# A wide feed-forward layer's second square product by Strassen's seven products of quarters

### What does this kernel compute?

```python
def _L1_ffn_ref(x, w1_w, w1_s, w2_w, w2_s, h1_w, h1_s, h2_w, h2_s, w3_w, w3_s):
    D_IN, D_HID = (256, 1024)
    def _tlin(x, w, s):
        return jnp.einsum('bsi,oi->bso', x, w) * s
    h = jax.nn.silu(_tlin(x, w1_w, w1_s)) * _tlin(x, w2_w, w2_s)
    h = jax.nn.gelu(_tlin(h, h1_w, h1_s), approximate=False)
    h = jax.nn.gelu(_tlin(h, h2_w, h2_s), approximate=False)
    return _tlin(h, w3_w, w3_s)
...
    x = x + jnp.tanh(g_ffn[1]) * _L1_ffn_ref(_layernorm(x, axis=-1), ...)
```

### Which lines change?

The second square layer (weights h2) is no longer done as 8 x 8 chunk products. Its weights are cut in quarters (output chunks m and m + 4, input chunks k and k + 4), and its activations too (input chunks, and tokens in halves of 256, HQ). Seven products of quarters take the place of eight. GpSimd makes four sums of weight quarters once, in group 0 (`weight_sums`). VectorE makes the sums of the activations' quarters out of the first layer's Gelu (`quarters_split`), ScalarE the high f16 parts of all seven blocks, VectorE the low ones. TensorE gathers what may be summed in PSUM there (`first_products`, `last_products`), ScalarE copies one product out of PSUM, and VectorE adds the rest (`first_sums`, `last_sums`). The first square layer keeps its matmuls, in the order of output chunks 0, 4, 1, 5, 2, 6, 3, 7. The maximum of the high parts goes; ScalarE takes sums of squares instead. GpSimd's and VectorE's share of the panels' rounding moves in part to ScalarE, the number of panels checked in each group is 5, 13, 13, 13, and the last layer (w3) takes its input chunks in another order.

The diff, cut to its core:

```diff
-NCHK = 11
+CHECKED = (0, 5, 18, 31, 44)
+CHUNKS = (0, 4, 1, 5, 2, 6, 3, 7)
+ORDER = (*range(8), *(8 + 2 * m + q for m in CHUNKS for q in range(2)), *(24 + 2 * m + q for m in CHUNKS for q in range(2)),
+         *range(40, 44))
+BY_ACT = (*range(8, 20), *range(24, 40))
+BY_DVE = (*range(8), *range(20, 24), *range(40, 44))
...
+            def weight_sums(m):
+                top, low_ = 3 * FK + 2 * m, 3 * FK + 2 * (m + 4)
+                for w in (top, top + 1, low_, low_ + 1):
+                    rounded(eng, ORDER.index(w))
+                own(eng.tensor_tensor(Ws[:, 0, m, :], panel(low_), panel(low_ + 1), ALU.add))
+                own(eng.tensor_tensor(Ws[:, 2, m, :], panel(top), panel(low_), ALU.subtract))
+                own.done()
+                own(eng.tensor_tensor(Ws[:, 1, m, :], Ws[:, 0, m, :], panel(top), ALU.subtract))
+                own.done()
+                eng.tensor_tensor(Ws[:, 3, m, :], panel(top + 1), Ws[:, 1, m, :], ALU.subtract).then_inc(pool_ws, 1)
...
                 root(2, g + 1)
+                if g == 0:
+                    weight_sums(0)
                 add_row(g + 1)
+                if g == 0:
+                    for m in range(1, 4):
+                        weight_sums(m)
                 root(3, g + 1)
...
+            def quarters_split(g, s, more):
+                p, m = s // 2, s // 2 + 4 * (s % 2)
+                q = quarters[p % 2]
+                def low_blocks(n, to, of):
+                    eng.wait_ge(q_hh[n], 4 * g + p + 1)
+                    eng.scalar_tensor_tensor(Hl[:, p, to, :], q[:, of, :], HALF_SCALE, Hh[:, p, to, :],
+                                             ALU.mult, ALU.subtract).then_inc(q_hl[n], 1)
+                eng.wait_ge(f_act[m], base(g, 2) + 3)
+                if s % 2 == 0:
+                    eng.tensor_tensor(q[:, 1, :], q[:, 2, :], q[:, 0, :], ALU.subtract).then_inc(q_t1, 1)
+                else:
+                    eng.wait_ge(q_t1, 4 * g + p + 1)
+                    eng.tensor_tensor(q[:, 3:5, :], q[:, 6:7, :].to_broadcast([P, 2, HQ]), q[:, 1:3, :],
+                                      ALU.subtract).then_inc(q_t23, 1)
+                    eng.wait_ge(q_t23, 4 * g + p + 1)
+                    eng.tensor_tensor(q[:, 7, :], q[:, 5, :], q[:, 3, :], ALU.subtract).then_inc(q_t4, 1)
+                if g == 0:
+                    round_panel(20 + s if s < 4 else 36 + s)
+                elif s < 7:
+                    check_panel()
+                if s % 2 == 0:
+                    low_blocks(0, slice(0, 2), slice(0, 2))
+                else:
+                    low_blocks(1, slice(2, 4), slice(3, 5))
+                    low_blocks(2, slice(4, 7), slice(5, 8))
+                if more and s == 1:
+                    x2(g + 1)
+                if more and s == 6:
+                    low3(g + 1)
+            def first_sums(g, m):
+                x_, y_ = bank[2 * (m % 3)], bank[2 * (m % 3) + 1]
+                q = quarters[m % 2]
+                eng.wait_ge(r_first, 4 * g + m + 1)
+                eng.wait_ge(r_copy, 4 * g + m + 1)
+                eng.tensor_tensor(q[:, 4, :], x_[:, HQ:GN], q[:, 4, :], ALU.add).then_inc(r_u, 1)
+                eng.wait_ge(r_u, 4 * g + m + 1)
+                own(eng.tensor_tensor(q[:, 5, :], y_[:, HQ:GN], q[:, 4, :], ALU.add))
+                own.done()
+                eng.tensor_tensor(q[:, 3, :], y_[:, 0:HQ], q[:, 5, :], ALU.add).then_inc(r_c22, 1)
+            def last_sums(g, m):
+                y_ = bank[2 * (m % 3) + 1]
+                q = quarters[m % 2]
+                eng.wait_ge(r_last, 4 * g + m + 1)
+                eng.tensor_tensor(q[:, 1:3, :], y_[:, :].rearrange("p (n t) -> p n t", n=2),
+                                  q[:, 4:5, :].to_broadcast([P, 2, HQ]), ALU.add).then_inc(r_c, 1)
+            def low_chunks(g, m):
+                eng.wait_ge(r_hh, 4 * g + m + 1)
+                both_ = slice(m, m + 5, 4)
+                eng.scalar_tensor_tensor(hA[1][:, both_, :], quarters[m % 2][:, 0:4, :].rearrange("p (c n) t -> p c (n t)", c=2),
+                                         HALF_SCALE, hA[0][:, both_, :], ALU.mult, ALU.subtract).then_inc(r_hl, 1)
+            def square_layers(g, more):
+                for s in range(FK):
+                    quarters_split(g, s, more)
+                first_sums(g, 0)
+                check_panel()
+                first_sums(g, 1)
+                check_panel()
+                if more:
+                    x3(g + 1)
+                last_sums(g, 0)
+                check_panel()
+                if more:
+                    normalise4(g + 1)
+                low_chunks(g, 0)
+                first_sums(g, 2)
+                last_sums(g, 1)
+                check_panel()
+                low_chunks(g, 1)
+                first_sums(g, 3)
+                last_sums(g, 2)
+                check_panel()
+                if g > 0:
+                    check_panel()
+                low_chunks(g, 2)
+                last_sums(g, 3)
+                low_chunks(g, 3)
...
+                if not general:
+                    square_layers(g, more)
+                for layer, h in ((1, b), (2, a)) if general else ():
                     for m in range(FK):
                         r = (8 * layer + m) % 3
-                        eng.wait_ge(f_act[m], g3 + (layer + 2))
-                        if general:
-                            own(eng.tensor_scalar(h[0][:, m, :], sg[:, r, :], HALF_SCALE, None, ALU.mult))
-                        else:
-                            c = first_peak + 2 + (layer - 1) * FK + m
-                            own(eng.tensor_scalar(h[0][:, m, :], sg[:, r, :], HALF_SCALE, None, ALU.mult, ALU.max,
-                                                  accum_out=peak[:, c:c + 1]))
+                        eng.wait_ge(f_act[m], base(g, 2) + (layer + 2))
+                        own(eng.tensor_scalar(h[0][:, m, :], sg[:, r, :], HALF_SCALE, None, ALU.mult))
                         own.done()
-                        eng.scalar_tensor_tensor(h[1][:, m, :], sg[:, r, :], HALF_SCALE, as_read(h[0][:, m, :], general),
+                        eng.scalar_tensor_tensor(h[1][:, m, :], sg[:, r, :], HALF_SCALE, h[0][:, m, :].bitcast(F32),
                                                  ALU.mult, ALU.subtract).then_inc(f_hl[m], 1)
-                        if not general and layer == 1 and m in (3, 5):
-                            q = (m - 3) // 2
-                            own(eng.tensor_reduce(peak[:, first_peak + q:first_peak + q + 1], hA[0][:, 4 * q:4 * q + 4, :], AX.XY,
-                                                  ALU.max, apply_absolute_value=True))
-                        if more and layer == 1 and m == 1:
-                            x2(g + 1)
-                        if more and layer == 1 and m == 7:
-                            low3(g + 1)
-                        if more and layer == 2 and m == 2:
-                            x3(g + 1)
-                        if more and layer == 2 and m == 3:
-                            normalise4(g + 1)
-                        c = 8 * (layer - 1) + m - (FK + FK - NCHK if g == 0 else 0)
-                        if not general and 0 <= c < NCHK:
-                            check_panel(NCHK * g + c)
...
+            turn = [0]
+            def round_panels(count):
+                for n in BY_ACT[turn[0]:turn[0] + count]:
+                    raw_there(eng, n)
+                    eng.activation(panel(ORDER[n]), raw_panel(n), ACT.Sign if n >= 3 * FK else ACT.Copy).then_inc(act_pan, 1)
+                turn[0] += count
...
+            def square_of(src_, c):
+                eng.activation(sg[:, 0:2, :], src_, ACT.Square, accum_out=squares[:, c:c + 1]).then_inc(act_sq, 1)
+            def quarters_split(g, s, more):
+                p, m = s // 2, s // 2 + 4 * (s % 2)
+                q = quarters[p % 2]
+                def high_blocks(n, to, of):
+                    eng.activation(Hh[:, p, to, :], q[:, of, :], ACT.Copy, scale=HALF_SCALE).then_inc(q_hh[n], 1)
+                eng.wait_ge(f_pe, FK * (base(g, 2) + 1) + s + 1)
+                if s >= 4:
+                    eng.wait_ge(q_hl[2], 4 * g + p - 1)
+                elif g > 0:
+                    eng.wait_ge(r_hl, 4 * (g - 1) + p + 3)
+                eng.activation(q[:, 5:7, :] if s % 2 else q[:, 0:3:2, :], bank[s % 4][:, :].rearrange("p (n t) -> p n t", n=2),
+                               ACT.Gelu, scale=colv[:, C_H1 + m:C_H1 + m + 1]).then_inc(f_act[m], 1)
+                if s % 2 == 0:
+                    if g == 0:
+                        round_panels(1)
+                    eng.wait_ge(q_t1, 4 * g + p + 1)
+                    high_blocks(0, slice(0, 2), slice(0, 2))
+                else:
+                    eng.wait_ge(q_t23, 4 * g + p + 1)
+                    high_blocks(1, slice(2, 4), slice(3, 5))
+                    eng.wait_ge(q_t4, 4 * g + p + 1)
```

(204 more changed lines are left out.)

146 lines of the change are left out of this document (66 added, 80 removed).

### Where does the old version spend its time?

One profiled execution on the slowest core, in us unless ns is written; L12 is line 12 of the kernel. 1 busy time (PEld: TensorE's weight loads), 2 busy tenths in 40 slices (PEclk: granted clock), 3 DMA queues, 4 the chain that ended last, 5 costly groups with the idle time before them and its releaser, 6 DMA issues.

```text
span 481.6 us, 7951 instructions
## 1 busy us (share of the span) xinstructions
PE 458.1 (95%) x2754; PEld 289.3 (60%) x2754; DVE 346.8 (72%) x934; ACT 216.9 (45%) x444; POOL 150.8 (31%) x154
## 2 busy tenths in 40 slices
PE   7989989997898999999999999999999999999993
PEld 7877879997896444555644454654445474444452
DVE  3988888966776869867577987447895836668443
ACT  4679937773557976511372121336221135421210
POOL 1787767757850610100360301054120101000000
PEclk9999999997999999999999999999999999999997
DMA  8978536896743983213140330032122002023001
GB/s 284 388 269 262 160 94 164 272 310 191 229 128 111 320 293 119 69 41 89 36 140 22 88 87 2 0 117 59 45 87 67 0 1 87 24 66 88 22 1 52
DMA packets 34483, 58.83 MB, mean 122 GB/s; under 512 B 4545, under 2 KB 18369, under 8 KB 34370
## 3 DMA queue, kind: packets, MB, share of 16 engines
q1 hardware_dynamic: 29776, 47.12, 30.2%
q0 software_dynamic: 3840, 10.49, 7.8%
q10 hardware_dynamic: 818, 0.61, 0.4%
HBM read 47.85 MB, written 14.42 MB: 129 GB/s over the span
## 4 chain that ended last, share of the span: by engine, by line
PE 66%; DVE 10%; DMA 4%; POOL 3%; issue 3%; ACT 2%; POOLq 0%
PE bank L2088 18%; PE bank L2089 18%; PE bank L2058 6%; PE bank L2061 6%; PE bank L1665 3%; PE bank L2119 3%; PE bank L2120 3%; PE bank L1666 3%; PE bank L1667 3%; DMA xg<-xb_dram,perm 2%; DVE peak L1366 2%; DVE Bh L1358 2%; DVE stage L1307 2%; POOL xg L668 2%; PE bank L1902 1%
## 5 line engine op out<-in xcount | busy, mean ns | idle before, releaser
L1639 ACT ACTIVATE sg<-bank,colv 128x512 f32<-128x512 f32 x64 | 44.0, 687 | 166.2 <-PE bank L2089 165.8
L2088 PE MATMUL bank<-Bh,Wh 128*128 128x512 f16 x256 | 97.1, 379 | 0.3 <-DVE Bl L1361 0.3
L2088 PE MATMUL bank<-Ah,Wh 128*128 128x512 f16 x256 | 97.1, 379 | 0.0
L2089 PE MATMUL bank<-Al,Wh 128*128 128x512 f16 x256 | 97.0, 379 | 0.0
L2089 PE MATMUL bank<-Bl,Wh 128*128 128x512 f16 x256 | 97.0, 379 | 0.0
L1358 DVE TENSOR_SCALAR_CACHE_REDUCE Ah<-sg 128x512 f16<-128x512 f32 x32 | 21.9, 683 | 45.2 <-ACT sg L1639 45.2
L2088 PEld LDWEIGHTS bank<-Ah,Wh 128*128 128x128 f16 x256 | 25.1, 98 | 32.0 <-DVE Al L1342 1.7
L2088 PEld LDWEIGHTS bank<-Bh,Wh 128*128 128x128 f16 x256 | 25.0, 98 | 30.9 <-DVE Bl L1361 1.7
L1665 PE MATMUL bank<-EL,turned 128*128 (+1 forms) x133 | 42.9, 322 | 0.3 <-ACT yb L1570 0.3
L2089 PEld LDWEIGHTS bank<-Bl,Wh 128*128 128x128 f16 x256 | 25.1, 98 | 29.2
L2089 PEld LDWEIGHTS bank<-Al,Wh 128*128 128x128 f16 x256 | 25.1, 98 | 28.9
(11 more groups left out here) (311 smaller groups left out, 997.7 us busy)
## 6 DMA issues: line engine op xcount, KB each, us to landing
stage<-panels SPq DMA_DIRECT2D x44, 256.0 KB, 2.6
raw_late<-panels SPq DMA_DIRECT2D x28, 256.0 KB, 4.1
ES<-experts SPq DMA_DIRECT2D x16, 384.0 KB, 5.3
ys_dram<-yb SPq DMA_DIRECT2D x47, 128.0 KB
raw_early<-panels SPq DMA_DIRECT2D x16, 256.0 KB, 4.8
ys_dram<-x SPq DMA_DIRECT2D x1, 1920.0 KB, 8.5
X<-x SPq DMA_DIRECT2D x3, 512.0 KB, 7.1
xb_dram<-xb SPq DMA_DIRECT2D x3, 512.0 KB, 4.5
```

What stands on the lines that cost most here:

```text
L1639: eng.activation(sg[:, (8 * layer + m) % 3, :], bank[m % 4][:, :], ACT.Gelu, scale=colv[:, c + m:c + m + 1]).then_inc(f_act[m], 1)
L2088: mm(bank[m % 4][:, :], w[:, kk, :], h[0][:, k, :], start=k == 0, stop=False)
L2089: ins = mm(bank[m % 4][:, :], w[:, kk, :], h[1][:, k, :], start=False, stop=k == FK - 1 and not general)
```

### How long did it take before?

| what | value |
|---|---|
| time, median of three runs | 481.97 us (481.96 to 485.54) |
| profiled execution: its time, and its span | 483.47 us, 481.6 us |
| TensorE (PE) busy | 458.1 us, 95% of the span |
| TensorE weight load (PEld) | 289.3 us, 60% |
| VectorE (DVE) busy | 346.8 us, 72% |
| ScalarE (ACT) busy | 216.9 us, 45% |
| GpSimd (POOL) busy | 150.8 us, 31% |
| share of PE in the chain that ended last | 66% (DVE 10%, DMA 4%) |
| the two matmul lines of the square layers in that chain, L2088 and L2089 | 18% and 18% |
| mean granted clock of TensorE | 0.984 |

### Did it help?

The kernel now needs 4.1% more time.

The changed kernel took 502.67 us (median of ten runs) against 483.38 us before (median of ten): a ratio of 1.041, with an interval of 1.037 to 1.045. It is slower, by some 19 us. The profiled execution took 507.12 us, with a span of 505.3 us.

What follows compares the result with a forecast made beforehand. The prediction took the FFN as bound by TensorE and summed 482.0 - 13.3 (fewer columns) + 13.0 (added waits) to about 481.5 us. Holding its waits rather long, it predicted 480.5 us, range 472 to 488.

Steps and rivals of the forecast that it cites:

- the border between the two square layers: Between the square layers: VectorE's about 28 us of work covered by 27.6 us of matmuls; 0.5 us per group, 2 us.
- The fewer matmul columns: Second square layer: 128 matmuls of 512 columns become 224 of 256, saving 3.3 us per group, 13.3 us in all.
- The waits ahead of the last layer: Ahead of w3: a 4.1 us VectorE and ScalarE chain idles TensorE 1.5 to 3 us per group, some 8.5 us.
- The end: Kernel's end: the range check can no longer hide and the last outputs queue behind it, 1.5 us.
- Group 0: In group 0, GpSimd's weight sums and the added rounding on ScalarE may cost 1 us.
- The strongest rival: Seven-product layer: VectorE falls behind throughout, TensorE waits over 5 us per group, 489 us; no chance of its own given.

### Why was the prediction wrong?

The prediction was 480.5 us with a range of 472 to 488 and 0.48 on no change beyond 1%; the kernel took 502.7 us. The step that failed is the border between the two square layers: the prediction took VectorE's 28 us of work there as covered by 27.6 us of matmuls, at 0.5 us in each group, and added 1 us for group 0. From the stage times of the traces, an estimate of what these 3 us became, with 2 us of waits inside the seven-product layer, is 20 to 23 us (18.2 us lost in the four groups, plus 11 to 13.3 us for the fewer columns, less the 9.0 us by which the last layer grew).

**Main cause.** Between the square layers the new kernel needs a chain that goes to and fro between ScalarE and VectorE for each pair of chunks: Gelu, difference, high blocks, low blocks, each in the fixed order of its engine's queue, with the next Gelu behind the high blocks of the last. Whatever delays VectorE there delays the Gelus, and TensorE with them. Two edits took away a part of the delay. With the next group's rows (6.5 us in one piece on VectorE) spread over three chunks, the kernel took 494.2 us; without the weight sums on GpSimd, 496.8 us; without both, 488.3 us, against 502.5 us with both (the sums made but not read) and 481.4 us for the kernel before. So some 14.2 of the 21 us come from these two, with an interval of 3 to 4 us either way.

**The fewer matmul columns: right.** The text gave 3.3 us in each group. In the last group, where little else stands in the way, the layer fell from 27.6 to 24.9 us, 2.8 us, with a wait of 0.19 us for VectorE in it. The starts of matmuls of 256 columns are 0.108 us apart, half of those of 512. (With the 0.11 us that the prediction read, its 224 matmuls come to 24.6 and not 24.3 us; and its terms add up to 481.7, not 481.5 us. Neither changes the outcome.)

**The waits ahead of the last layer: right, and as large as said.** The text had a chain of VectorE's sum, two Gelus, a cast and a low part at 4.1 us, and 1.5 to 3 us of waits in each group. The changed kernel's groups by form, with the mean ns behind the comma, add up to 4.2 us:

```profile
L1451 DVE SCALAR_TENSOR_TENSOR Al<-quarters,Ah 128x1024 f16<-128x1024 f32 x16 | 19.6, 1225 | 22.9 <-ACT Ah L1801 22.9
...
L1801 ACT ACTIVATE Ah<-quarters 128x1024 f16<-128x1024 f32 x16 | 16.9, 1057 | 0.5
...
L1799 ACT ACTIVATE quarters<-quarters,colv 128x512 f32<-128x512 f32 x16 | 11.3, 706 | 0.0
...
L1445 DVE TENSOR_TENSOR quarters<-bank,quarters 128x512 f32<-128x512 f32 x16 | 10.9, 681 | 0.0
...
L1798 ACT ACTIVATE quarters<-quarters,colv 128x256 f32<-128x256 f32 x16 | 8.1, 508 | 21.8 <-DVE quarters L1445 21.8
```

The last layer grew by 2.5, 2.2, 2.2 and 2.1 us, 9.0 in all, where 8.5 were forecast.

**The end: under by 1 us.** 1.5 us were forecast for the range check that now runs ahead of the last outputs. The stretch behind the last matmul grew by 2.6 us in the profiled run of the changed kernel and by 1.9 to 2.9 us in its variants. Only 0.7 of the 2.6 us lie ahead of VectorE's last addition; what lengthened the rest, behind it, from 6.8 to 8.7 us, no run took apart.

**The border between the square layers: wrong by a factor of about six in groups 1 and 2.** They lost about 3 and 4 us there, where the text had 0.5 us: their seven-product layers took 31.4 and 32.4 us, and 28.4 would be the 3.3 us less than before. VectorE's total was not the error: in group 1 it was busy for 28.3 us between its first difference and the end of its low blocks. But the work is not spread evenly: 6.5 us of it stand in one piece behind the second chunk, in front of the third's quarters, and ScalarE stands still meanwhile. In the changed kernel's trace ScalarE's high block waits 6.25 us in group 1 for VectorE's first difference after that piece. The second difference after it then took 2.84 us instead of 0.68, beside GpSimd's row addition of 2.70 us, and ScalarE waited for it once more:

```profile
284.13 0.63 ACT L1750 ACTIVATE Hh<-quarters 128x512 f16<-128x512 f32 x1 [6.25 <-DVE quarters L1407]
...
284.99 2.70 POOL L738 TENSOR_TENSOR X<-X,crow 128x1024 f32<-128x1024 f32 x1
...
285.40 2.84 DVE L1410 TENSOR_TENSOR quarters<-quarters 128x512 f32<-128x512 f32 x1
```

In group 1 TensorE waited 2.3 us inside the first products of the seven-product layer, for the Gelu of the last chunk, and then 0.55 us for a low block; in group 2 it waited 2.3 us and then ran at a lower clock for a while. With the rows spread, these groups took 80.8 us each instead of 83.1 and 84.0, which is 0.4 us better than before the change. That edit also moved the row addition, which then fell beside a pair of low blocks (3.70 us instead of 1.56) and no longer beside a difference; what each of the two was worth was not separated.

**Group 0: forecast at 1 us more than the others, measured at 11 to 12.** It took 95.1 us against 81.0 before, groups 1 and 2 83 and 84 us. Its excess has these parts, as far as the runs tell them apart:

- GpSimd's weight sums, 4.9 us of it (group 0 took 90.3 us without them). The text had charged them as work that TensorE might wait for. TensorE did not: with the sums made but not read group 0 stayed at 95.1 us. What they do is hold up VectorE, ahead of the seven-product layer and inside it, where TensorE's wait of 1.9 us for VectorE's sums was gone without them. For this chip the Trainium skill, "SBUF — State Buffer", section "Who interferes with whom", says that an instruction of VectorE with two SBUF inputs contends with one of GpSimd that reads SBUF, that one in a two-port fast mode (a cast can be) contends too, and that there the one issued first keeps the shared ports until it ends. The trace agrees: VectorE's difference of two SBUF tensors that took 0.68 us alone took 1.64 us beside a sum of 1.51 us, and a cast 1.38 us instead of 0.42, while its sums that read PSUM beside GpSimd's last weight sums kept their 0.42 us.
- With the rows spread and the weight sums gone, group 0 still took 6.5 us more than groups 1 and 2. Rounding ScalarE's panels where it waits anyway took 1.1 us off. Moving the squares behind the next Gelu as well took another 1.5 us off, but only 0.4 us of that is a shorter wait; the rest is TensorE's clock, which came back earlier. The 4 us that are left are, on TensorE, a wait of 2.90 us for the last Gelu, where groups 1 and 2 have one of 0.88, and 17 matmuls behind it at the lower clock, 1.7 us. Why that Gelu is late no run took apart. The traces show two candidates: VectorE waits 2.6 to 3.4 us for an f32 panel, whose load stands in the queue behind one that waits until VectorE has rounded a panel in the fourth chunk (the ring holds 12 panels), and GpSimd's row addition, which stretches a pair of low blocks from 1.7 to 3.7 us.

**TensorE's clock: not in the forecast.** A wait can cost more than its length. After the wait of 2.0 us in group 0, and again after 5.09 us, matmuls of 256 columns started 0.213 us apart instead of 0.108, the lower of the two levels (1.2 and 2.4 GHz). The timeline of TensorE at the end of the second such stretch, and the windows (TensorE's granted clock is the third number from the end) around it:

```profile
214.66 0.42 PE L2249 MATMUL bank<-Hl,Wh 128*128 128x256 f16 x1
214.87 0.42 PE L2248 MATMUL bank<-Hh,Ws 128*128 128x256 f16 x1
...
216.17 0.27 PE L2249 MATMUL bank<-Hl,Wh 128*128 128x256 f16 x1
216.28 0.27 PE L2248 MATMUL bank<-Hh,Ws 128*128 128x256 f16 x1
...
210.00:215.00 5.00, 2.21 (x11) 1.59 (x12) 4.17 (x5) 2.52 (x5) 3.59 (x4) 0.50 0.02 3
215.00:220.00 5.00, 4.46 (x37) 3.62 (x36) 3.41 (x6) 3.84 (x8) 0.12 (x1) 0.90 0.00 0
```

In both stretches together about 25 matmuls started 0.105 us later than at full clock each, some 2.6 us in group 0. But each stretch ended in a wait for VectorE's low blocks (1.48 and 0.54 us), and in their timelines nothing that VectorE and ScalarE did ahead of these blocks waits for the slow matmuls, so at full clock TensorE would have waited longer there instead: in the changed kernel's group 0 the lower clock cost little or nothing. In the kernel without the weight sums no wait came behind its 26 slow matmuls, and they cost 2.6 us. The same wait of 2.32 us was followed by full clock in group 1 and by 0.82 and then 0.84 in group 2: 17 late matmuls, 1.7 us, in place of the second wait of group 1, which accounts for the 0.9 us between their seven-product layers; windows of group 1 and group 2:

```profile
300.00:305.00 5.00, 4.45 (x41) 3.79 (x40) 3.92 (x7) 2.90 (x5) 0.00 (x0) 1.00 0.21 52
...
380.00:385.00 5.00, 2.68 (x18) 1.88 (x16) 3.89 (x8) 2.54 (x5) 0.00 (x0) 0.82 0.22 65
385.00:390.00 5.00, 5.00 (x40) 4.29 (x39) 2.93 (x6) 2.99 (x6) 0.00 (x0) 0.84 0.00 0
```

**The strongest rival** in the text was that VectorE falls behind inside the seven-product layer, at 489 us. It was the right engine, but for the most part at the wrong place: inside the seven-product layer the waits for VectorE's sums were 1.9 us in group 0, none in groups 1 and 2 and 0.2 us in group 3. It fell behind ahead of it.

**What stays open.** Why the last Gelu of group 0 is still 2 us later than in the other groups with both delays gone; what the 6.5 us piece and the row addition behind it are worth one by one; and what lengthened the end behind VectorE's last addition.

### What carries over to other kernels?

When a change turns a one-way stream (matmul, Gelu, split) into a chain that goes to and fro between two engines with queues in order, do not compare totals of busy time: lay out the two queues for one group and look for the longest piece that stands in front of the chain. Here a piece of 6.5 us, which stands in three of the four groups, cost some 8 us in all (502.5 us against 494.2 with it spread, the shift of GpSimd's row addition included), where TensorE had no wait of over 0.2 us between the square layers of the kernel before. Work that is moved to GpSimd is not free for VectorE: where VectorE's instructions have both inputs in SBUF, price each that meets a GpSimd instruction at about the length of that one (here 1.64 us beside 1.51, and 2.84 beside 2.70). And a saving of 3 us in 81 on the engine that sets the time pays only if the new chains at the layers' borders stay under it; here the border ahead of the last layer alone took 2.1 to 2.5 us of it.

### What did the runs show of the hardware that was not expected?

- VectorE beside GpSimd on SBUF: differences at 1.26 to 1.64 us instead of 0.42 to 0.68, a cast at 1.38 instead of 0.42, and two low blocks at 4.67 instead of 1.68 us, the last beside a weight sum and a row addition of 2.80 us. Sixteen sums of GpSimd, 20.8 us in all, lengthened group 0 by 4.9 us.
- The clock after a short stop of TensorE is not always the same: after 2.32 us it stayed at 1.00 in one group and fell to 0.82 in the next. After 2.00 us in group 0 it had fallen too.
